# The low-part score product over 128 partitions, with the high part of q in a tile of its own

**Profiler page.** The page is one execution under the profiler, slowest core; times in us unless marked ns, Lnnn a source line. Parts: engine busy times, 40 slices in busy tenths (PEclk is TensorE's granted clock), DMA queues, the critical chain, the costliest instruction groups (busy, mean ns, idle before and its releaser), DMA issues. The chain is left out here.

```text
span 607.1 us, 9890 instructions
## 1 busy us (share of the span) xinstructions
PE 541.2 (89%) x3178; PEld 425.8 (70%) x3179; DVE 387.2 (64%) x972; ACT 305.8 (50%) x552; POOL 182.2 (30%) x269
## 2 busy tenths in 40 slices
PE   1997976999988989999999999954899999999995
PEld 1645864797877866666766766733888888888883
DVE  4986678647375564776865757535666666666661
ACT  1486362215315574555555646413666666666661
POOL 3704449102033123464423231011122222222222
PEclk9999999899999985999999999985999999999999
DMA  8995020000010038000000000991122221222212
GB/s 337 391 335 173 2 70 1 0 1 1 0 36 1 1 123 362 9 28 28 28 1 28 1 27 8 357 354 55 17 37 31 35 37 34 33 34 34 34 18 25
DMA packets 25779, 47.44 MB, mean 78 GB/s; under 512 B 2192, under 2 KB 21136, under 8 KB 25360
## 3 DMA queue, kind: packets, MB, share of 16 engines
q1 hardware_dynamic: 21232, 41.35, 19.0%
q0 software_dynamic: 4080, 5.15, 5.7%
q10 hardware_dynamic: 432, 0.49, 0.3%
HBM read 32.01 MB, written 14.98 MB: 77 GB/s over the span
## 5 line engine op out<-in xcount | busy, mean ns | idle before, releaser
L1596 PE MATMUL ps<-split,xsT 128*128 128x352 f32 x552 | 95.9, 331 | 0.7 <-DVE split L1246 0.7
L1596 PEld LDWEIGHTS ps<-split,xsT 128*128 128x128 f32 x552 | 89.9, 192 | 1.0 <-issue 1.0
L1118 DVE TENSOR_REDUCE nmax<-ps 128x1 f32<-128x128 f32 (+7 forms) x64 | 48.3, 756 | 42.1 <-PE ps L1507 41.2
L1246 DVE TENSOR_TENSOR split<-early,split 128x1408 fp32r<-128x1408 f32 x46 | 72.6, 1618 | 1.9 <-ACT split L784 1.9
L1618 PE MATMUL ps<-mid,work 128*128 (+1 forms) x276 | 67.9, 387 | 0.8 <-ACT work L773 0.8
L784 ACT CAST split<-early 128x1408 fp32r x46 | 62.7, 1366 | 0.9 <-issue 0.9
L1618 PEld LDWEIGHTS ps<-mid,work 128*128 128x128 f32 (+1 forms) x276 | 49.7, 189 | 13.4 <-issue 8.7
L1227 DVE TENSOR_TENSOR work<-work,ps 128x704 f32<-128x704 f32 x23 | 20.4, 888 | 56.8 <-PE ps L1596 56.8
L565 POOL TENSOR_TENSOR rstd<-mhalf 128x1 f32<-128x1 f32 x23 | 11.4, 496 | 138.7 <-ACT work L780 138.7
L1502 PE MATMUL ps<-k_hi,q_split 128*128 128x512 f32 (+3 forms) x96 | 43.8, 456 | 3.2 <-ACT mid L715 1.3
L1504 PE MATMUL ps<-k_lo,q_split 64*128 64x512 f32 (+3 forms) x96 | 44.0, 458 | 0.0
(11 more groups left out here) (249 smaller groups left out, 1160.0 us busy)
## 6 DMA issues: line engine op xcount, KB each, us to landing
early<-m_w SPq DMA_DIRECT2D x16, 704.0 KB, 8.4
expert_in<-pad SPq DMA_DIRECT2D x8, 1040.0 KB, 12.5
mid<-m_w SPq DMA_DIRECT2D x8, 640.0 KB, 10.4
work<-expert_in SPq DMA_DIRECT2D x23, 130.0 KB, 2.5
early<-factors SPq DMA_DIRECT2D x1, 2048.0 KB, 12.4
early<-wq SPq DMA_DIRECT2D x1, 2048.0 KB, 16.8
mid<-f_w SPq DMA_DIRECT2D x1, 2048.0 KB, 21.2
rows<-x_in SPq DMA_DIRECT2D x2, 512.0 KB, 5.3
```

The lines of the kernel that those rows point to most:

```text
L1118: V.tensor_reduce(nmax[:, u:u + 1], src, AX_X, ALU.max, negate=True).then_inc(s_max, 1)
L1246: V.tensor_tensor(lo, (ew1, ew3)[w][:, bass.ds(e, 1), :], hi.bitcast(F32), ALU.subtract).then_inc(s_wlo[w], 1)
L1596: last = mm(ps[:, 2 * w + a, 0:IH], xsT[px][b][:, k, :], split_w[w][pw][:, k, a * IH:(a + 1) * IH], start=(k == 0 and px == pw), stop=(k = ...
```

**Timings so far.**

| what | value |
|---|---|
| three timed runs | 609.03, 610.9, 611.15 us (median 610.9) |
| profiled execution, first to last instruction | span 607.1 us |
| mean granted TensorE clock | 0.959 of full speed |
| TensorE matmuls busy | 541.2 us (89%) |
| TensorE weight loads busy | 425.8 us (70%) |
| VectorE busy | 387.2 us (64%) |
| ScalarE busy | 305.8 us (50%) |
| GpSimd busy | 182.2 us (30%) |
| score products with `k_hi`, line 1502 | 96, busy 43.8 us |
| score products with `k_lo`, line 1504 | 96, busy 44.0 us |

**Task.**

```python
# per block: x = x + f(layernorm(x)); the change acts in the third block
def _L1_attn_ref(normalized_resid_pre, W_Q, W_K, W_V, W_O):   # x: 1 x 1024 x 256
    ...
    q = jnp.einsum('bpd,hdk->bphk', x, W_Q)      # 32 query heads of 64
    k = jnp.einsum('bpd,ndk->bpnk', x, W_K)      # 8 key heads of 64
    v = jnp.einsum('bpd,ndk->bpnk', x, W_V)
    gq = q.reshape(b, s, n_kv, g, d_head).transpose(0, 1, 3, 2, 4)
    scores = jnp.einsum('bqgnh,bknh->bnqk', gq, k) / jnp.sqrt(jnp.float32(d_head))
    causal = jnp.triu(jnp.ones((s, s), dtype=bool), k=1)
    scores = jnp.where(causal, IGNORE, scores)
    pattern = jax.nn.softmax(scores, axis=-1)
    z = jnp.einsum('bknh,bnqk->bqnh', v, pattern)
    return jnp.einsum('bqnh,nhd->bqd', z, W_O)
    ...
x = x + _L0_attn_ref(...)   # state-space mixer and gated feed-forward
x = x + _L0_ffn_ref(...)    # rank-8 mixing
x = x + _L1_attn_ref(...)   # the attention above
x = x + _L1_ffn_ref(...)    # 8 experts, top 2, gated, inner width 704
```

**Modification.** The second score product takes all 128 partitions: its stationary operand is `q_hi_alone`, the high part of q in the head's own half and zeros in the other, and its moving operand is all of `k_lo`. GpSimd makes the new tile with two multiplications by a 0/1 column for each pair of heads. The tile lies just below `k_hi` in `early`. One more of the late expert weight blocks therefore waits for the end of the scores, the order of the late blocks differs, and the first splits wait for all fills of the projections instead of the first four.

```diff
--- before.py
+++ after.py
@@ -102,6 +102,8 @@
 
         K_AT = 2 * E * KD * I - HEADS * T
         k_hi = view(overlay("k_hi", K_AT, HEADS * T), 0, HEADS, T)
+        QA_AT = K_AT - HEADS * P
+        q_hi_alone = view(overlay("q_hi_alone", QA_AT, HEADS * P), 0, HEADS, P)
 
 
         FAC_AT = -(-KD * N_IN // 8) * 8
@@ -373,7 +375,8 @@
 
             sp.wait_ge(s_qa, scalar_fills(FILLS - 1))
             sp.wait_ge(s_qd, vector_fills(FILLS - 1))
-            early_w3 = (K_AT - E * KD * I) // (KD * I)
+            early_w3 = (QA_AT - E * KD * I) // (KD * I)
+            below_k = -(-(K_AT - E * KD * I) // (KD * I))
             for e in range(E):
                 sp.dma_start(ew1[:, e], m_w1[:, e]).then_inc(s_e13, 16)
             for e in range(early_w3):
@@ -384,11 +387,13 @@
                 sp.wait_ge(s_x3, t + 1)
                 sp.dma_start(out[t * P:(t + 1) * P, :], x[:, t, :]).then_inc(s_out, 16)
 
-            for e in range(early_w3, E):
+            for e in range(below_k, E):
                 heads_over = -(-(E * KD * I + (e + 1) * KD * I - K_AT) // T)
                 sp.wait_ge(s_sc, (TT - 1) * HEADS + min(heads_over, HEADS))
                 sp.dma_start(ew3[:, e], m_w3[:, e]).then_inc(s_e13, 16)
             sp.wait_ge(s_sc, TT * HEADS)
+            for e in range(early_w3, below_k):
+                sp.dma_start(ew3[:, e], m_w3[:, e]).then_inc(s_e13, 16)
             below_v = 2 * QB * T // (IB * D)
             for e in range(below_v):
                 sp.dma_start(ew2[:, e, 0:(IB - 1) * D], m_w2[:, e]).then_inc(s_e2, 16)
@@ -514,10 +519,14 @@
                 if m >= HEADS // 2:
                     pool.wait_ge(s_sc, 2 * (m - HEADS // 2) + 2)
                 for h in range(2):
+                    nc.gpsimd.tensor_scalar(q_hi_alone[:, 2 * pair + h, :], qT[:, pair, i * P:(i + 1) * P],
+                                            (le_m, gt_m)[h][:, DH - 1:DH], None, ALU.mult).then_inc(s_qhi, 1)
+                pool.wait_ge(s_qhi, 4 * m + 2)
+                for h in range(2):
                     half, other = slice(h * DH, (h + 1) * DH), slice((1 - h) * DH, (2 - h) * DH)
                     nc.gpsimd.tensor_copy(q_split[half, 2 * pair + h, :],
                                           qT[half, pair, i * P:(i + 1) * P]).then_inc(s_qhi, 1)
-                pool.wait_ge(s_qhi, 2 * m + 2)
+                pool.wait_ge(s_qhi, 4 * m + 4)
                 for h in range(2):
                     half, other = slice(h * DH, (h + 1) * DH), slice((1 - h) * DH, (2 - h) * DH)
                     nc.gpsimd.tensor_tensor(q_split[other, 2 * pair + h, :], qT[half, pair, i * P:(i + 1) * P],
@@ -527,8 +536,8 @@
 
             pool.wait_ge(s_padded, (E + 1) * 16)
             pool.wait_ge(s_rstd, GROUPS * PH_MOE)
-            pool.wait_ge(s_qa, scalar_fills(QB - 1))
-            pool.wait_ge(s_qd, vector_fills(QB - 1))
+            pool.wait_ge(s_qa, scalar_fills(FILLS - 1))
+            pool.wait_ge(s_qd, vector_fills(FILLS - 1))
             for m in range(HEADS // 2):
                 split_queries(m)
             for i in range(TT + 2):
@@ -1493,7 +1502,6 @@
 
             def scores(u):
                 i, n = divmod(u, HEADS)
-                half = slice(64 * (n % 2), 64 * (n % 2) + 64)
                 if u >= 2:
                     pe.wait_ge(s_pr, u - 1)
                 pe.wait_ge(s_qs, 2 * (u // 2) + 2)
@@ -1501,7 +1509,7 @@
                     w = min((i + 1) * P - a * 512, 512)
                     mm(ps[:, 2 * (u % 2) + a, 0:w], q_split[:, n, :], k_hi[:, n, a * 512:a * 512 + w],
                        start=True, stop=False)
-                    mm(ps[:, 2 * (u % 2) + a, 0:w], q_split[half, n, :], k_lo[half, n // 2, a * 512:a * 512 + w],
+                    mm(ps[:, 2 * (u % 2) + a, 0:w], q_hi_alone[:, n, :], k_lo[:, n // 2, a * 512:a * 512 + w],
                        start=False, stop=(a < i // 4))
                 c = (i % 4) * P
                 mm(ps[:, 2 * (u % 2) + i // 4, c:c + P], ident_b[:, :], neg_a[:, :],
```

**Effect.** The edit saved 1.5% of the run time.

The changed kernel is faster: ratio 0.985 to the kernel before, 95% interval 0.981 to 0.989, so about 602 us where the kernel before takes 611.0. (Two of its four runs, 610.4 and 613.6 us at a lower granted clock, are left out of the ratio; the two others are 602.0 and 600.0 us.) The profiled execution has a span of 600.2 us, 6.9 us less than before. The two profiled executions were timed at 602.0 and 609.0 us, and the 609.0 is the quickest of the kernel before, so their traces show 7 of the 9 us. They were timed 1.8 and 1.9 us over their own spans.

A forecast was written before the change was run, and what follows sets the result against it. TensorE was taken to set the pace in attention, 220 to near 400 us. 31 us saved less 14 (delay 4, tiles 0 and 1 4, half clock 1, VectorE 4, weights 1) gave 17 to 18: 593 us, range 584 to 603.

The forecast's parts named there:

- The alternation of 128 and 64 partitions exposes the load: Score products in attention: changing height exposes weight loads; full height saves 0.69 us per two-block unit, 0.30 per one-block unit.
- 31 us of TensorE time: Attention's score and mask products: hidden loads save 22 us in two-block units plus 9.5 us in one-block units.
- 4 of it given back in the later tiles: Later query tiles: with TensorE shortened by a fifth, VectorE is nearly as loaded, so 4 us of saving is lost.
- 22 less 4: Query tiles 4 to 7: 22 us of TensorE time saved, 4 us given back for VectorE's load.
- The late start: Start of attention: GpSimd waits for the last projection fills; first scores near 223.9 instead of 220.2 us, 4 us delay.
- GpSimd at 2.3 to 2.5 us a pair: Query tiles 0 and 1: they go at GpSimd's pace per pair of heads, losing 4 us of saving.
- 1 us for a longer half clock: Start of attention: a longer stretch at half clock costs 1 us.
- The order of the expert weights, 1 us: Late expert weights: one more 704 KB block costs perhaps 1 us.
- The way to the other side: Score products: load stays exposed, nothing saved, late start and GpSimd's work add 5 us, 616 us; slower given 0.05.

**Why the prediction was right in direction and mechanism, and 9 us too good.**

The main cause of the outcome: with both score products 128 partitions high, the weight load of each hides behind the product before it. That is worth 27 us: with only the product made full height, on the query tile that exists already, the kernel takes 583.4 us against 610.1. What the change adds around it takes 18 back. With the late start of GpSimd's splits added the kernel takes 587.5 us, with the new order of the expert weights 589.6 (a step within the noise), and with GpSimd's multiplications, which pace the first four query tiles, the 602 us of the changed kernel. That is 1 us inside the slow end of the forecast range of 584 to 603, so the range held only just.

- *The alternation of 128 and 64 partitions exposes the load, 0.69 us per unit with two column blocks.* Right. A unit's scores and mask went from 1.79 to 1.10 us, the 0.69 that was forecast. Two products that were both cut to 64 partitions followed every 0.23 us as well, which rules out that half height as such pays. The Trainium skill, "TensorEngine Tiling (Array Packing)", Key Properties, says that changing the tiling mode drains TensorE; these traces agree, as a load begins only when the product before it has gone through, and they give the price here, 0.1 to 0.2 us a change, 0.69 us for the four changes in a unit. The Trainium skill, "TensorE: Matmul & The Clock Gate", under what overlaps and what does not in Part 3, has weight loads overlap a running product only where the row groups differ; here the loads of 128-row weights are hidden behind 128-row products, so the measurement decides against it.
- *31 us of TensorE time, 4 of it given back in the later tiles because VectorE is nearly as loaded.* Right in size, not in its reason. Tiles 4 to 7 saved 17.3 us, where 22 less 4 was forecast: the score products became 20.6 us shorter and 3 us came back before the transposes. But TensorE's waits in those tiles, 1.0 us in all, are on ScalarE's copies and none on VectorE; what makes the rest of the 3 us stays open. The tiles have the same lengths with and without the GpSimd work, so nothing of GpSimd's reaches them.
- *The late start: first scores near 223.9 us, and 4 us of delay.* They began at 223.88 us, but by luck: the last fill was done 0.9 us earlier than was taken (220.58 us), and from there to the first scores it took 3.3 us, where 2.45 was forecast. The delay is right by a run: with only the late start added to the product, the kernel took 587.5 instead of 583.4 us.
- *GpSimd at 2.3 to 2.5 us a pair costs 4 us of saving in tiles 0 and 1 and nothing in tiles 2 and 3; 1 us for a longer half clock.* This is the step that failed. The two multiplications of a pair were priced like two copies, 0.64 us; they take 1.19 us. Each works on 128 partitions by 128 columns where a copy has 64 partitions; no run separates the partitions from the operation. A pair takes 3.05 us, where it was 1.77, and GpSimd is busy 8.8 us of every 10. A query tile costs it four pairs, 12.2 us, and tile 0 took 12.4. In tiles 1 and 3 the splits delay a factor in the same queue that the routing of finished rows to the experts needs, and TensorE waited 3.1 and 1.5 us at that place. Tiles 0 to 3 became 5.1 us longer, where the terms of the prediction make them 4.5 us shorter; with the start, tile 4 began 8.7 us later than before, where those terms put it at about the same time. That 9 us is nearly the whole of the miss. With copies in place of the multiplications from tile 1 on, thus nearly at the price that was assumed, the kernel took 596.4 us. The remaining 3 us to the forecast of 593 fit tiles 2 and 3, for which nothing was forecast: with 2.47 us a pair they still took 17.4 and 17.5 us, against 15.2 and 16.9 with no such work.
- *1 us for a longer half clock.* Half clock went from 20 to 30 us within the first 40 us of attention, and with the product alone it is only 10 us. What lengthens it is not shown: it is 20 us in the kernel before, where TensorE is full, and 17 us with the product and the late start, where the tiles are no longer for it. What it can cost is seen with GpSimd's work in place and the product at 64 partitions: query tile 2 took 22.2 instead of 16.4 us with TensorE idle for 0.1 us, so by half clock and not by waiting. No run holds the clock fixed, so how the 13 us between tiles 0 to 3 of the changed kernel and of the product alone divide between direct waiting and half clock stays open.
- *The order of the expert weights, 1 us.* Small, as said: of the 1.6 us more between the last mask and the first expert tile, the order alone made 0.5 when it was added to the product and the late start.
- *The way to the other side, the load exposed for another reason, 616 us.* The mechanism held, so it did not come. Its second half was priced too low: with GpSimd's work in place and the product left at 64 partitions the kernel took 623.1 us, 13 us over the kernel before, not 5.

**What to carry to other kernels.**

Look for neighbouring matmuls whose weight tiles differ in height, and compare start to start with a place where they do not: if the spacing differs by a weight load, give neighbours one shape. If the new operand has to be made, price it on the maker's own rows for the same partitions and columns, and multiply it up to the stage in which it must keep pace; an engine that looks 30% busy over the kernel may have no room in the tiles where the consumer is fastest. Look also at what else stands in the maker's queue behind the new work, as the routing's factor did here. A load exposed or hidden moves the time fully only where the supplier keeps up. The kernel with the full-height product on the existing tile is the quickest here, 583.4 us, but it adds to each score the low part of q times the other head's low part of k, which does not belong there. A copy of `k_lo` for every head, with zeros in the other head's half, would remove that term and be made once, not for every query tile; no run tried it.

**What the runs showed of the hardware.**

- Products of 512 columns follow every 0.23 us whether both weight tiles are 128 or both 64 partitions high; a change between the two heights costs 0.1 us (into the bf16 mask product, 0.32 against 0.23 us) to 0.2 us (between two score products, 0.43 against 0.23) more.
- GpSimd's multiplication by a column over 128 x 128 takes 0.6 us, twice its copy of 64 x 128 at 0.31 us.
- The half clock at the start of attention is not fixed in length: 10 us with the product alone, 17 with the late start added, 20 before, 30 in the changed kernel, 44 with GpSimd's work and the product at 64 partitions. No run shows what sets the length.
